# Differential attention: both query halves in one pass, with ones summed over pairs of exponential blocks

## The edit

Both query halves of layer one go through the keys together, block by block, so that a step's four values-products are (map, query half). GpSimd adds the exponentials of two neighbouring key blocks, and the ones are summed by TensorE over these sums, into a bank of their own that the ring gives up (three banks are left in it). The blocks of exponentials grow from four to six; the two new ones lie in room for x, whose rows there are loaded in the phase after the attention. One normalisation of a head takes the place of two, and the string of letters is new (D is a sum of ones). Layer two keeps its order.

```diff
+JOINT_PRING = 6
 SUM_LAG = 2
+ONES_BEHIND = 1
...
+        self.joint = not causal
+        self.ring = RING - 1 if self.joint else RING
+        self.prob_ring = JOINT_PRING if self.joint else PRING
+        if self.joint:
+            self.steps = [(qc, kt, 0) for kt in range(KT) for qc in range(QC)]
+        else:
+            self.steps = [(qc, kt, max(0, kt - QPC * qc) * P)
+                          for qc in range(QC) for kt in range(QPC * (qc + 1))]
+        self.rounds = KT if self.joint else len(self.steps)
+        self.outputs = 1 if self.joint else QC
...
+                elif what == "D" and first_skipped:
+                    first_skipped -= 1
+                elif what == "D":
+                    out.append(("ones", *divmod(done["ones"], KT // 2)))
+                    done["ones"] += 1
+                    if done["ones"] % (KT // 2) == 0:
+                        turns.append(done["ones"] // (KT // 2) - 1)
+                elif what == "T" and turns and self.joint:
+                    n = turns.pop(0)
+                    out += [("turn", n, 0), ("turn", n, 1)]
...
-L0 = Layer("l0", D, D, False, "VUQWWPRSUWRQVQVVWRQRUUQWUUURRQWQURSQWWXURUVRQWUVRQVQWWRVRQSWWQVSPTTRVSWWWVQR",
-           24, (4, 3))
+L0 = Layer("l0", D, D, False, "UDQUURQUWRQUUURWQURQWRQUUURDQRUUUQWRQUUWXURQUDRUUQURWQURUUQDRUUUQRWQURUQUWTRUU",
+           24, (6, 9))
...
+        prob += more_prob
...
+        p_ones = p_ring[:, RING - 1, :]
+        pairs = [room[:, :, :].bitcast(F32) for room in part_room]
...
+            def add_pair(n, s):
+
+                i = pair_index(n, s)
+                room, step = i % PART_BUFFERS, n * S + s
+                if i < PART_BUFFERS:
+                    pool.wait_ge(stored[room], 16 * PARTS * len(range(room, L.units, PART_BUFFERS)))
+                else:
+                    pool.wait_ge(ones_summed, (i - PART_BUFFERS) // QC + 1)
+                pool.wait_ge(exped, 2 * (step + 1))
+                pool.tensor_tensor(pairs[room], prob[(step - QC) % L.prob_ring][:, :, :], prob[step % L.prob_ring][:, :, :],
+                                   ALU.add).then_inc(paired, 1)
...
-                if L.bank_at[item] >= RING:
-                    pe.wait_ge(freed, L.bank_at[item] - RING + 1)
+                if L.bank_at[item] >= L.ring:
+                    pe.wait_ge(freed, L.bank_at[item] - L.ring + 1)
...
+            def sum_values(n, kt):
+
+                if n == kt == 0:
+                    pe.wait_ge(v_kept, NT)
+                if n and kt == 0:
+                    pe.wait_ge(out_copied, n)
+                pe.wait_ge(exped, 2 * (n * S + QC * (kt + 1)))
+                tile, col = L.v_column(n)
+                v = v_sb[:, (tile + kt) * L.v_dims + col:(tile + kt) * L.v_dims + col + VD]
+                for sub in range(2):
+                    for qc in range(QC):
+                        r0 = (2 * sub + qc) * VD
+                        summing = pe.matmul(p_out[r0:r0 + VD, :], v, prob[(n * S + QC * kt + qc) % L.prob_ring][:, sub, :],
+                                            start=kt == 0, stop=kt == KT - 1)
+                summing.then_inc(summed, 1)
+
+            def sum_ones(n, p):
+
+                if n and p == 0:
+                    pe.wait_ge(ones_copied, n)
+                pe.wait_ge(paired, QC * (n * KT // 2 + p + 1))
+                for sub in range(2):
+                    for qc in range(QC):
+                        r0 = (2 * sub + qc) * VD
+                        room = (QC * (n * KT // 2 + p) + qc) % PART_BUFFERS
+                        summing = pe.matmul(p_ones[r0:r0 + VD, :], ones[:, :], pairs[room][:, sub, :],
+                                            start=p == 0, stop=p == KT // 2 - 1)
+                summing.then_inc(ones_summed, 1)
...
+            def copy_values(n):
+                act.wait_ge(summed, (n + 1) * KT)
+                if n:
+                    act.wait_ge(filled, L.filled_at["turn", n - 1, 0])
+                act.activation(sums[:, 0, :], p_out[:, :], ACT.Copy).then_inc(out_copied, 1)
+
+            def copy_ones(n):
+                act.wait_ge(ones_summed, (n + 1) * KT // 2)
+                if n:
+                    act.wait_ge(filled, L.filled_at["turn", n - 1, 1])
+                act.activation(sums[:, 1, :], p_ones[:, :], ACT.Copy).then_inc(ones_copied, 1)
...
-                if step >= PRING:
-                    act.wait_ge(summed, step - PRING + 1)
-                act.activation(prob[step % PRING][:, sub, off:CH], p_score[:, at % SCORE_BANKS, off:CH], ACT.Exp,
+                if step >= L.prob_ring and L.joint:
+                    m, older = divmod(step - L.prob_ring, S)
+                    act.wait_ge(summed, m * KT + L.steps[older][1] + 1)
+                    act.wait_ge(paired, pair_index(m, older) + 1)
+                elif step >= L.prob_ring:
+                    act.wait_ge(summed, step - L.prob_ring + 1)
+                act.activation(prob[step % L.prob_ring][:, sub, off:CH], p_score[:, at % SCORE_BANKS, off:CH], ACT.Exp,
...
+            def keep_joint(n):
+
+                values, ones_at = (p_ring[:, L.bank_at["turn", n, i] % L.ring, :].rearrange("p (b s w) -> p b s w", b=QPC, s=4)
+                                   for i in range(2))
+                dve.wait_ge(filled, L.filled_at["turn", n, 1])
+                if n:
+                    dve.wait_ge(out_kept, n)
+                dve.reciprocal(recip[:, :, :, 0], ones_at[:, :, :, 0]).then_inc(out_recip, 1)
+                dve.wait_ge(out_recip, n + 1)
+
+                dve.tensor_tensor(half[:, :, :, :].rearrange("p j b w -> p b j w"), values, recip[:, :, :, :].to_broadcast([P, QPC, 4, VD]),
+                                  ALU.mult).then_inc(freed, 2)
+                dve.wait_ge(freed, L.bank_at["turn", n, 1] + 1)
+                tile = (n // NH) * KT
+                to = attn[:, :].rearrange("p (t c) -> p t c", c=D)[:, tile:tile + KT, (n % NH) * VD:(n % NH + 1) * VD]
+                dve.scalar_tensor_tensor(
+                    out=to, in0=half[:, 2:4, :, :].rearrange("p q b w -> p (q b) w"), scalar=neg_lambda,
+                    in1=half[:, 0:2, :, :].rearrange("p q b w -> p (q b) w"), op0=ALU.mult, op1=ALU.add).then_inc(out_kept, 1)
...
+            if rows:
+                dve.wait_ge(rows_in, 16 * len(rows))
...
-                            [(x_tiles, x0.rearrange("(t p) d -> p t d", p=P)), (wo_stage, by_k(A["L0_attn_wo_T"]))],
-                            qkv0_w, x_stage, A["x_T"])
+                            [(x_tiles[:, a:b, :], x0_tiles[:, a:b, :]) for a, b in ((0, 2), (4, 6), (8, NT))]
+                            + [(wo_stage, by_k(A["L0_attn_wo_T"]))], qkv0_w, x_stage, A["x_T"],
+                            [x_area.taken_by(f"prob{i}", [P, 2, CH], F32, (2 * i + 1) * 2 * CH) for i in range(2)])
...
+                      rows=[(x_tiles[:, a:b, :], x0_tiles[:, a:b, :]) for a, b in ((2, 4), (6, 8))])
```

More of the change, by code:

```diff
@@ L148, in heads @@
         S, U = len(self.steps), len(self.pairs)
-        done = {"score": [SUM_LAG] * 2, "maxima": [self.first_pairs] * 2, "sum": 0, "shift": 1}
-        out, turns = [("score", *divmod(i, S), sub) for i in range(SUM_LAG) for sub in range(2)], []
+        ahead = SUM_LAG * (QC if self.joint else 1)
+        done = {"score": [ahead] * 2, "maxima": [self.first_pairs] * 2, "sum": 0, "ones": 0, "shift": 1}
+        out, turns = [("score", *divmod(i, S), sub) for i in range(ahead) for sub in range(2)], []
+        first_skipped = ONES_BEHIND
         def take(name, size, sub):
@@ L171, in heads @@
                 elif what == "W":
-                    n, s = divmod(done["sum"], S)
+                    n, s = divmod(done["sum"], self.rounds)
                     out.append(("sum", n, s))
                     done["sum"] += 1
-                    if s in self.qc_last:
+                    if not self.joint and s in self.qc_last:
                         turns.append((n, self.qc_last.index(s)))
+        if self.joint:
+            out += [("ones", *divmod(i, KT // 2)) for i in range(done["ones"], HEADS * (KT // 2))]
+            return out + [("turn", HEADS - 1, 0), ("turn", HEADS - 1, 1)]
         return out + [("turn", *t) for t in turns]
@@ L256, in attention_phase @@
                   for at, x in zip(w_at, widths)]
[L258 removed]
+        w_area = Area(ctx, nc, f"{L.name}_w_hi", max(KD * sum(widths), PRING * 2 * CH + 2 * CH + 4 * QPC * VD + KT * VD))
         w = [Split(w_area.taken_by(f"w{n}", [P, KD, x], F32R, at),
@@ L309, in attention_phase, with pair_index @@
         jobs += [(staged[2][:, i, :], w[2][:, i, :], w_in[2]) for i in range(KD)]
+        def pair_index(n, s):
+            qc, kt, _ = L.steps[s]
+            return (n * KT // 2 + kt // 2) * QC + qc
         def slot(p):
@@ L450, in _ @@
                     prepare_wo(step)
+            def add_pair(n, s):
[8 more added lines that the diff above has]
+                                   ALU.add).then_inc(paired, 1)
```

(54 more changed lines are left out.)

35 lines of the change are left out of this document (19 added, 16 removed).

## The program it belongs to

```python
q = (x @ wq.T).reshape(b, t, NUM_HEADS, 2, HEAD_DIM)      # 16 heads, HEAD_DIM 16
k = (x @ wk.T).reshape(b, t, NUM_HEADS, 2, HEAD_DIM)
v = (x @ wv.T).reshape(b, t, NUM_HEADS, 2 * HEAD_DIM)
attn1 = _attn(q1, k1, v)          # softmax(q1 k1 / 4) v
attn2 = _attn(q2, k2, v)
attn = attn1 - lambda_full * attn2
rms = jax.lax.rsqrt(jnp.mean(attn * attn, axis=-1, keepdims=True) + EPS)
attn = attn * rms * subln_w * (1.0 - LAMBDA_INIT)
return attn.reshape(b, t, -1) @ wo.T
...
x = _layernorm(x + _L0_attn_ref(x, ...), axis=-1)
x = _layernorm(x + _L0_ffn_ref(x, ...), axis=-1)
x = _layernorm(x + _L1_attn_ref(x, ...), axis=-1)   # causal
x = _layernorm(x + _L1_ffn_ref(x, ...), axis=-1)
```

## The kernel as it stood

| | before |
|---|---|
| time, median of 3 (range) | 2409.13 us (2406.16 to 2413.46) |
| profiled execution: time, span | 2410.03 us, 2408.3 us |
| busy share of the span: TensorE, VectorE, ScalarE, GpSimd | 97%, 68%, 51%, 11% |
| granted TensorE clock, mean | 0.983 of full speed |

### Profiler output for the unedited kernel

The page is one execution under the profiler, slowest core; times in us unless marked ns, Lnnn a source line. Parts: engine busy times, 40 slices in busy tenths (PEclk is TensorE's granted clock), DMA queues, the critical chain, the costliest instruction groups (busy, mean ns, idle before and its releaser), DMA issues. The chain is left out here.

```text
span 2408.3 us, 43565 instructions
## 1 busy us (share of the span) xinstructions
PE 2324.1 (97%) x15600; PEld 1328.4 (55%) x15600; DVE 1626.7 (68%) x3789; ACT 1231.6 (51%) x2454; POOL 260.5 (11%) x412
## 2 busy tenths in 40 slices
PE   6999999999999999999999999988899999999989
PEld 5663333333333333377888888876644444444477
DVE  2347888888888888374444444453379898888667
ACT  3126766776776676642212212243156676666734
POOL 4000000000100000050000000002012212112152
PEclk9999999999999999999999999998899999999999
DMA  5653322222322200002000000002632122220011
GB/s 194 158 143 63 96 28 28 28 28 39 43 28 28 28 2 2 4 29 70 27 27 27 26 26 24 2 1 77 143 57 42 28 37 42 42 42 3 2 40 57
DMA packets 58285, 109.09 MB, mean 45 GB/s; under 512 B 11820, under 2 KB 23084, under 8 KB 58088
## 3 DMA queue, kind: packets, MB, share of 16 engines
q1 hardware_dynamic: 56776, 101.30, 20.5%
q0 software_dynamic: 1312, 5.24, 0.6%
HBM read 73.75 MB, written 31.46 MB: 44 GB/s over the span
## 5 line engine op out<-in xcount | busy, mean ns | idle before, releaser
L612 ACT ACTIVATE l_w_hi_prob<-l_p_work 128x512 f32<-128x512 f32 (+3 forms) x1792 | 871.1, 553 | 350.7 <-PE l_p_work L504 333.6
L669 DVE TENSOR_REDUCE l_maxima<-l_p_ring 128x1 f32<-128x512 f32 x1280 | 806.3, 683 | 129.4 <-PE l_p_ring L482 120.4
L524 PE MATMUL l_p_work<-l_w_hi_prob,v_all 128*32 128x512 f32 (+3 forms) x3584 | 805.7, 556 | 0.6 <-ACT l_w_hi_sums L592 0.2
L524 PE MATMUL l_p_work<-l_w_hi_prob,l_ones 128*32 128x512 f32 (+3 forms) x3584 | 805.7, 556 | 0.0
L504 PE MATMUL l_p_work<-xT_all 50*128 50x512 f32 (+3 forms) x1680 | 427.6, 409 | 0.0
L482 PE MATMUL l_p_ring<-xT_all 48*128 48x512 f32 (+3 forms) x1680 | 427.5, 411 | 0.0
L482 PEld LDWEIGHTS l_p_ring<-xT_all 48*128 48x128 f32 x1680 | 216.5, 185 | 234.2 <-DVE l_maxima L669 155.8
L524 PEld LDWEIGHTS l_p_work<-l_w_hi_prob,v_all 128*32 128x32 f32 x3584 | 166.4, 109 | 318.2 <-issue 201.6
L504 PEld LDWEIGHTS l_p_work<-xT_all 50*128 50x128 f32 x1680 | 221.9, 185 | 162.4 <-ACT l_w_hi_prob L612 114.2
L666 DVE CUSTOM_DVE_ANT_0 l_masked_scores<-l_p_ring,l_mask 128x128 bf16<-128x128 f32 (+3 forms) x512 | 235.4, 486 | 50.5 <-PE l_p_ring L482 45.1
L1212 DVE SCALAR_TENSOR_TENSOR ffn_h<-ffn_p_u,ffn_group_scales,ffn_silu 128x512 f32<-128x512 f32 x64 | 48.0, 751 | 205.4 <-PE ffn_p_u L228 194.5
(11 more groups left out here) (153 smaller groups left out, 3058.2 us busy)
## 6 DMA issues: line engine op xcount, KB each, us to landing
xT_all<-q_parts SPq DMA_DIRECT2D x180, 128.0 KB
q_parts<-l_part SPq DMA_DIRECT2D x64, 256.0 KB
xT_all<-k_parts SPq DMA_DIRECT2D x90, 128.0 KB
k_parts<-l_part SPq DMA_DIRECT2D x40, 256.0 KB
xT_all<-k_parts SPq DMA_DIRECT2D x90, 64.0 KB
x<-in_x_T SPq DMA_DIRECT2D x4, 1024.0 KB, 11.1
x<-in_L_attn_x POOLq DMA_DIRECT2D x1, 4096.0 KB, 14.8
ffn_w<-in_L_ffn_gate_w_T SPq DMA_DIRECT2D x8, 512.0 KB, 3.6
```

Source lines behind the costliest of these rows:

```text
L524: summing = pe.matmul(p_out[r0:r0 + VD, off:CH], lhs, prob[step % PRING][:, sub, off:CH], start=first, stop=final)
L612: act.activation(prob[step % PRING][:, sub, off:CH], p_score[:, at % SCORE_BANKS, off:CH], ACT.Exp, scale=HD ** -0.5).then_inc(exped, 1)
L669: dve.tensor_reduce(to, scores, AX.X, ALU.max).then_inc(freed, 1)
```

## Forecast, written ahead of the run

TensorE (floor 22.6 us a head) and VectorE (22.0 us) were to bound layer one's attention at 23.6 us a head. Saving 2.5 us on 32 heads, 80 us, less some 6 us, gave 2335 us, 8 in 10 between 2308 and 2378.

## Measured

New time over old: 0.9887, so faster.

| | before | after |
|---|---|---|
| time, median (range) | 2411.3 us (2406.16 to 2415.59) | 2384.64 us (2380.61 to 2385.74) |
| ratio, 95% interval | | 0.9887 (0.9863 to 0.9912) |
| span of the profiled execution | 2408.3 us | 2378.5 us |
| busy share: TensorE, VectorE, ScalarE, GpSimd | 97%, 68%, 51%, 11% | 95%, 69%, 52%, 37% |

The kernel became 1.1% faster, some 27 us; 74 us were forecast (2335 us, counted from a median of 2409 us for the kernel before). Up to the end of layer one's attention the two profiled executions are 28.7 us apart (its last write starts at 1019.57 and 990.90 us), at the end of the span 29.8 us. So nearly all of it happens where the change acts, and loading a part of x in the next phase cost nothing that shows.

The account below looks back on a forecast made before the run.

Parts of the forecast that it names:

- the same: Whole kernel: the outcome of no clear change in time, chance 0.04, beside faster 0.87 and slower 0.09.
- The step that failed: Layer one's attention: TensorE and VectorE, coupled through three banks, run dry around the turns; 23.6 us a head over TensorE's 22.6.
- A second term: Layer one's attention: GpSimd's eight additions a head, about 2.5 us each, 20 us a head, stay under the other engines.
- What TensorE saves: Layer one's attention: four of sixteen sum steps go, 0.87 to 0.97 us each, 3.5 us a head; TensorE's floor becomes 22.6 us.
- VectorE and TensorE within a few per cent of each other: Layer one's attention: VectorE at 22.0 us a head, TensorE at 22.6, within 3%, coupled through three banks; 23.6 us expected.
- GpSimd busy, but under the others: Layer one's attention: eight additions of 1024 columns a head, about 2.5 us each, 20 us a head, below the other engines.
- The slower side: Layer one's attention: GpSimd's addition beside VectorE takes 4 us, a head 32 us, ending near 2590 us; chance of slower 0.09.
- The 6 us given back elsewhere: Outside the heads: some 6 us lost to pairs of maxima in the projections with three banks and later-loaded rows of x.

## Looking back

### Why the prediction was wrong

The direction was right and the size was not. Fewer products with ones, the additions moved to GpSimd and one normalisation in place of two were forecast to save 2.5 us on each of 32 heads, 80 us, of which 6 us would come back elsewhere; the kernel gained 27 us, and a steady head fell from 26.2 to 24.53 us, 1.67 us. A gain of under 2% was the outcome ("the same") to which the forecast gave a chance of 0.04.

The step that failed is the price of the waits that three banks bring. A head was put at TensorE's floor of 22.6 us plus 1.0 us for running dry, and no row gave that 1.0 us. By the starts in the traces the floor is about 23.05 us, and 1.48 us come on top, because scores and maxima hold 11.36 us of TensorE's time in a head instead of 9.88. A second term was put at nothing: GpSimd's additions, "under the others", held an operation of VectorE, which cost 8 us at the first head and 7.5 us over twelve later ones.

The main cause is the PSUM bank that the ring of maxima gave up to the sums of ones. With the changed kernel's work and order but four banks in the ring (the sums of ones go into the values' bank and are left incomplete, so that it serves for the timing alone) the kernel took 2338.9 us instead of 2384.6, and a steady head 23.56 us. The second cause is that GpSimd's long additions hold an operation of VectorE: with each addition cut to a quarter of its columns the kernel took 2358.4 us. The two savings were not run together, and they may overlap in part.

**What TensorE saves.** Four sum steps of sixteen were put at 3.5 us a head, at 0.87 us for steps in a row to 0.97 us for a single one, which gave the floor of 22.6 us. The starts in the traces give 14.99 us for the sixteen steps and 11.84 us for the twelve, 3.15 us. The step from which 0.97 us was read was itself the second of two in a row; in the same trace a lone step takes 1.00 us, and two in a row 1.74 to 1.86 us. Six of the sixteen steps stood right behind another one; of the twelve new ones eleven take the lone step's 1.00 us. From a head of 26.2 us, 3.15 us less is 23.05 us; that is an estimate, and the best steady head that any run reached is 23.56 us.

**VectorE and TensorE within a few per cent of each other.** The forecast saw that, and that three banks couple them, and still expected 23.6 us a head. It charged 1.0 us over the floor, and 1.48 us were measured. A fourth bank gives back 0.97 us of it; 0.51 us stay even then, most of it in the two groups of six scores and maxima behind the turn (1.03 and 1.19 us, where six undelayed ones take 0.90). That a head with four banks comes to the 23.6 us forecast for three is luck: its floor is higher than forecast by about as much as its waits are shorter. That VectorE itself was not full is shown by the fourth bank, with which it does the same maxima in 23.56 us. That TensorE was not full is shown by halving the columns of each maximum, which leaves TensorE's work alone and also gives 23.56 us. How much a bank can be worth is shown by the kernel before with three: 2488.7 us, 2.5 us more a head, with VectorE idle a fifth of the time. A sum of busy times cannot show this, because it is order that is lost. TensorE runs in a fixed order, so a maximum that finds no free bank stops the scores and sums behind it too (one such wait made a group of six take 1.42 us instead of 0.90), and VectorE then has nothing to reduce while TensorE catches up. Whether another order of the same work would lose less with three banks was not run.

**GpSimd busy, but under the others.** Its time was forecast well: 2.5 us an addition, 2.39 measured. That an engine under the others costs nothing was wrong. VectorE's last operation of a head takes both of its tensors from SBUF and lasts 0.48 us alone, but it ends only after the running addition: 0.82 us in steady heads, 1.17 to 1.85 us in the twelve heads in which GpSimd prepares wo as well, 6.47 us at the first head. The twelve heads were longer by about as much (25.2 us on average), the first interval by 8.0 us. With quarter additions the operation takes 0.48 us, steady heads and the twelve alike 24.35 us, and the first interval is 24.4 us instead of 32.5. Moving the loads that GpSimd issues at that point to SyncE's queue, and nothing else, gave the first interval back too (24.5 us; 2374.7 us in all). The slower side had been imagined as additions of 4 us that make GpSimd the slowest engine; the harm came from exclusion, at a good speed of the additions.

The Trainium skill, page "SBUF — State Buffer", section "SBUF: two separate sides", says that VectorE and GpSimd share a pair of ports under an exclusive lock: a VectorE operation with two SBUF inputs and a GpSimd operation that reads SBUF cannot hold it together, whichever starts first keeps it for its whole length, and the other one fully blocks. The trace agrees in the steady heads and the twelve: 0.48 us alone, and otherwise an end about 0.3 us behind that of the addition already running. At the first head it does not show who started first, as told at the end. VectorE's product with the reciprocals, which has one of its inputs in PSUM, stayed at 0.69 us in all of these heads.

**The 6 us given back elsewhere.** Pairs of maxima among the projections with three banks did delay the first exponential, from 175.9 to 179.5 us in the two profiled executions, and to between 181.3 and 181.9 us in the other runs with three banks; with the fourth bank it starts at 176.4. The part of x that is loaded later cost nothing that shows: the gain is 28.7 us at the end of the attention and 29.8 us at the end of the span.

So some 47 us were missing (74 forecast, 27 gained). A steady head longer by 0.93 us than the 23.6 us forecast makes about 29 us of it over 32 heads: 0.48 us of waits beyond the 1.0 us charged (0.18 us of a head go when the additions are short), 0.35 us that the sum steps do not give, and 0.1 us since the head before lasted 26.2 and not 26.1 us. The first head's 8 us and 0.35 to 1.05 us on each of the twelve heads, 7.5 us together, are most of the rest. Part of the twelve heads' loss goes with the bank too: with four banks they take 23.55 to 24.22 us against 23.56, 0.25 us more on average instead of 0.62. The likely reason, which was not tested, is that a ring with a spare bank lets TensorE go on while VectorE is held.

### What to carry to other kernels

A buffer between two engines that are both nearly full has a price in every round. Before giving a bank to something else, run the old kernel with that bank left empty, an edit of a few lines. Here that showed 2.5 us a head; the change, in an order laid out for three banks, paid 0.97 us, so the old kernel's number warns of the price but does not measure it. When work is moved to GpSimd, look for VectorE operations with both inputs in SBUF and ask which addition they will stand behind. Shorter pieces of GpSimd work held them less here, where each addition also did less in all; the same sum in shorter pieces, or one of VectorE's inputs put in PSUM, would be the next thing to run. Where a fixed order interleaves steps of two kinds, count a step by the starts in the trace, lone ones and those in a row apart.

### What was not expected of the hardware

One stall cost more than its own length. At the first head VectorE's operation was held 5.65 us beyond its usual 0.82 us, TensorE stood still for 5.93 us waiting for a bank, and the interval became 8.0 us longer than a steady one, because TensorE's granted clock fell to half after the stall. Stretches of the kernel after (us, then each engine's busy time and instructions, granted clock, DMA share, GB/s):

```profile
242.00:248.50 6.50, 0.58 (x4) 0.14 (x4) 6.50 (x3) 1.42 (x4) 5.55 (x4) 0.89 0.99 315
248.50:252.00 3.50, 3.48 (x14) 1.28 (x16) 1.82 (x4) 1.38 (x3) 0.00 (x0) 0.50 1.01 382
252.00:254.00 2.00, 2.00 (x12) 0.23 (x10) 1.82 (x3) 1.57 (x3) 0.41 (x1) 0.54 0.85 322
254.00:260.00 6.00, 6.00 (x44) 2.10 (x40) 5.03 (x9) 3.28 (x7) 3.66 (x2) 1.00 0.04 14
```

From 248.5 to 254 us it ran at 0.50 to 0.54 of full speed, the lower of its two levels (1.2 of 2.4 GHz), and a sum step took 1.86 us instead of 1.00. The loads that fill the DMA engines in these rows are not what lowers it. With the same loads issued by SyncE TensorE did not stand still, and it kept its clock beside them:

```profile
242.00:248.50 6.50, 6.21 (x45) 2.08 (x44) 5.85 (x10) 5.78 (x12) 4.56 (x3) 1.00 0.92 307
248.50:252.00 3.50, 3.50 (x26) 1.11 (x23) 3.37 (x7) 1.78 (x5) 2.17 (x1) 1.00 1.05 400
```

In the run with four banks in which ScalarE's copy of the values waits for the last sum of ones (2423.05 us) the clock fell behind shorter waits, in two of every three heads: TensorE stood idle for 0.83 us up to 428.62 us, the granted clock was 0.67 from 430 to 435 us, and a sum step there took 1.87 us. Over 300 to 640 us it was 0.95.

At that first head VectorE's operation was held from 241.39 us, while GpSimd's rows still show the issue of loads, and the additions start only at 242.92 us. With each addition cut to a quarter of its columns it began just as long after the start of that issue and was done in 0.65 us, before any addition began, so the issue alone did not hold it for long. Why it was caught before the additions began by these rows (rows of GpSimd are rough in their spans), and why the second addition went ahead of it there but not in later heads, these runs leave open.
